# Mixture of depths on its chosen tokens alone, by indirect transfers, and a rotation without swapped columns

## What was changed

In the projections of layer 0 the weight columns are ordered on the host so that all even dims stand in one chunk of 128 columns and all odd ones in the other. The swapped copies and their matmuls are gone; VectorE multiplies each chunk by the cosine and by the sine table and makes a piece of each chunk from the two chunks' products. The queries of a batch are stored together, then the keys, in transfers of 32 partitions.

In the mixture of depths each token gets its rank among the scores. All eight tiles of a batch are scattered by rank to DRAM with indirect transfers, the first 512 rows are loaded back, and the block runs on them alone. Its 512 updates go to DRAM, and for each tile of tokens an indirect transfer fetches row `rank` if the token was chosen, otherwise row `rank - 512`, which the gate multiplies by zero. The gate is halved and the input taken once instead of doubled (and the norm's epsilon divided by four). The ranking compares scores ahead of a tile with "at least", the others with "above", and looks at ties in the tile's own 128 columns alone. The four batches are unrolled, with the engines' work interleaved by hand. Half of the last normalising pass moves to ScalarE. The split of the weights moves from VectorE to GpSimd.

```diff
-        for c in range(DC):
-            for kind in ("q", "k"):
-                for n in range(NBLK):
-                    jobs += [(kind, n, c, "dve"), (kind + "_swapped", n, c, "dve")]
+        for kind in ("q", "k"):
+            for n in range(NBLK):
+                for c in range(DC):
+                    jobs.append((kind, n, c, "dve"))
...
+            return (i % 2, 2 * (i // 4), i // 2 % 2) if layer == 0 else (i // 4, 2 * (i // 2 % 2), i % 2)
...
+                    if layer == 0:
+                        for c in range(DC):
+                            for g in range(NG):
+                                src = nat[32 * g:32 * g + 32, 2 * i:2 * i + 2, c, :].bitcast(F32)
+                                dst = qk_d[b, i, g, :, 32 * c:32 * c + 32, :].rearrange("m p t -> p m t")
+                                sp.dma_start(dst, src).then_inc(s_qkd[i], 16)
...
-                    if kind in ("q", "k", "q_swapped", "k_swapped"):
-                        w = int(kind.endswith("swapped"))
-                        nc.vector.tensor_tensor(out=rt[:, w, piece % 2, :], in0=src, in1=rope[:, w, i0 * BLK:(i0 + 1) * BLK],
-                                                op=ALU.mult).then_inc(s_pd, 1)
-                        if w:
-                            if piece >= 2:
-                                dve.wait_ge(s_nat, b * NNAT + piece - 1)
+                    if kind in ("q", "k"):
+                        blk = slice(i0 * BLK, (i0 + 1) * BLK)
+                        prod = turned[:, piece // 2 % 2]
+                        nc.vector.tensor_tensor(out=prod[:, i1, :], in0=src, in1=rope[:, 0, blk], op=ALU.mult)
+                        nc.vector.tensor_tensor(out=prod[:, 2 + i1, :], in0=src, in1=rope[:, 1, blk], op=ALU.mult).then_inc(s_pd, 1)
+                        if i1 == DC - 1:
                             dve.wait_ge(s_pd, b * NPJ_DVE + nd + 1)
-                            nc.vector.tensor_tensor(out=full_piece(piece), in0=rt[:, 0, piece % 2, :], in1=rt[:, 1, piece % 2, :],
-                                                    op=ALU.add).then_inc(s_full, 1)
-                            piece += 1
+                            for x, y, op in ((prod[:, 0, :], prod[:, 3, :], ALU.subtract), (prod[:, 1, :], prod[:, 2, :], ALU.add)):
+                                if piece >= 2:
+                                    dve.wait_ge(s_nat, b * NNAT + piece - 1)
+                                nc.vector.tensor_tensor(out=full_piece(piece), in0=x, in1=y, op=op).then_inc(s_full, 1)
+                                piece += 1
...
+            def score_row(b):
                 sp.wait_ge(s_scc, b + 1)
+                sp.dma_start(score_d[b].rearrange("(n p) -> n p", p=P), scT[:, b, :]).then_inc(s_scd[b], 16)
+                sp.wait_ge(s_scd[b], 16)
+                sp.dma_start(row[:, b, :], score_d[b].partition_broadcast(P)).then_inc(s_row[b], 16)
+            score_row(0)
+            score_row(1)
+            sp.dma_start(w1[:, :, :], W["m_w1"].rearrange("(c p) n -> p c n", p=P)).then_inc(s_wt, 16)
+            sp.dma_start(w2[:, :, :], W["m_w2"].rearrange("(c p) n -> p c n", p=P)).then_inc(s_wt, 16)
+            sp.dma_start(b1[:, :], W["m_b1T"]).then_inc(s_wt, 16)
+            sp.dma_start(b2[:, :], W["m_b2"].partition_broadcast(P)).then_inc(s_wt, 16)
+            score_row(2)
+            sp.dma_start(x[:, 3, :, :], x_in[3].rearrange("(n p) d -> p n d", p=P)).then_inc(s_x[3], 16)
+            def load_chosen(b):
+                sp.wait_ge(s_sorted[b], 16 * TT)
+                if b >= 2:
+                    sp.wait_ge(s_tr, 2 * (b - 2) + 2)
+                sp.dma_start(xs[b % 2][:, :, :], sorted_x[b][0:TOPK].rearrange("(n p) d -> p n d", p=P)).then_inc(s_xs[b], 16)
+            def store_update(b):
+                sp.wait_ge(s_u, NSEL * b + NSEL)
+                sp.dma_start(update_d[b].rearrange("(n p) d -> p n d", p=P), up[b % 2][:, :, :]).then_inc(s_ud[b], 16)
+            def store_result(b):
+                sp.wait_ge(s_y, HALF * b + HALF)
+                sp.wait_ge(s_ya, HALF * b + HALF)
+                sp.dma_start(x_out[b].rearrange("(n p) d -> p n d", p=P), z[b % 2][:, :, :]).then_inc(s_out[b], 16)
...
+            def sort(b, t):
+                if t == 0:
+                    pool.wait_ge(s_slot, b + 1)
+                nc.gpsimd.indirect_dma_start(out=sorted_x[b][:, :], out_offset=bass.IndirectOffsetOnAxis(ap=slot[:, b, t:t + 1], axis=0),
+                                             in_=x[:, b, t, :], in_offset=None).then_inc(s_sorted[b], 16)
+            def fetch_updates(b):
+                pool.wait_ge(s_back, b + 1)
+                pool.wait_ge(s_ud[b], 16)
+                if b >= 2:
+                    pool.wait_ge(s_out[b - 2], 16)
+                for t in range(TT):
+                    nc.gpsimd.indirect_dma_start(out=z[b % 2][:, t, :], out_offset=None, in_=update_d[b][:, :],
+                                                 in_offset=bass.IndirectOffsetOnAxis(ap=back[:, b, t:t + 1], axis=0)).then_inc(s_g[b][t // HALF], 16)
+            def low_hidden(b, f):
+                pool.wait_ge(s_gh, FC * b + f + 1)
+                nc.gpsimd.tensor_tensor(out=hidp[:, 1, f, :], in0=gelu[:, f % 4, :],
+                                        in1=hidp[:, 0, f, :].bitcast(F32), op=ALU.subtract).then_inc(s_gl, 1)
+            for n, (full, parts) in enumerate(((w1, w1p), (w2, w2p))):
+                pool.wait_ge(s_wh, n + 1)
+                nc.gpsimd.tensor_tensor(out=parts[:, 1, :, :], in0=full[:, :, :], in1=parts[:, 0, :, :].bitcast(F32), op=ALU.subtract).then_inc(s_wl, 1)
+                if n == 0:
+                    for t in range(TT):
+                        sort(0, t)
+            for f in range(FC):
+                low_hidden(0, f)
+                sort(1, f)
+            for t in range(TT):
+                sort(2, t)
+            for f in range(FC):
+                low_hidden(1, f)
+            fetch_updates(0)
+            for t in range(TT):
+                sort(3, t)
+            for b in range(2, NBATCH):
+                for f in range(FC):
+                    low_hidden(b, f)
+                fetch_updates(b - 1)
+            fetch_updates(NBATCH - 1)
...
+            ranked = [Steps(dve, s_rk, NR, b) for b in range(NBATCH)]
+            def count_ahead(b, t):
+                steps = ranked[b]
+                if t == 0:
+                    steps.did(nc.vector.memset(ahead[:, b, 0, 0:1], 0.0))
+                for kind, lo, hi in ((0, 0, t * P), (1, t * P, T), (2, t * P, t * P + P)):
+                    if lo == hi:
+                        continue
+                    if t:
+                        dve.wait_ge(s_rk, NR * b + steps.n - 2)
+                    if kind < 2:
+                        steps.did(nc.vector.tensor_scalar(hit[:, kind, lo:hi], row[:, b, lo:hi], sc[:, b, t:t + 1], 0.0,
+                                                          ALU.is_ge if kind == 0 else ALU.is_gt, ALU.add, accum_out=ahead[:, b, kind, t:t + 1]))
+                    else:
+                        steps.did(nc.vector.scalar_tensor_tensor(out=hit[:, 2, 0:P], in0=row[:, b, lo:hi], scalar=sc[:, b, t:t + 1],
+                                                                 in1=before[:, :], op0=ALU.is_equal, op1=ALU.mult, accum_out=ahead[:, b, 2, t:t + 1]))
+            def choose(b):
+                dve.wait_ge(s_row[b], 16)
                 for t in range(TT):
+                    count_ahead(b, t)
+                steps = ranked[b]
                 steps.settled()
+                steps.did(nc.vector.tensor_tensor(out=rank[:, b, :], in0=ahead[:, b, 0, :], in1=ahead[:, b, 1, :], op=ALU.add))
                 steps.settled()
+                steps.did(nc.vector.tensor_tensor(out=rank[:, b, :], in0=rank[:, b, :], in1=ahead[:, b, 2, :], op=ALU.add))
                 steps.settled()
+                nc.vector.tensor_copy(slot[:, b, :], rank[:, b, :]).then_inc(s_slot, 1)
+                steps.did(nc.vector.tensor_scalar(chosen[:, b, :], rank[:, b, :], float(TOPK), None, ALU.is_lt))
+                steps.settled()
+                steps.did(nc.vector.scalar_tensor_tensor(out=back_f[:, b, :], in0=chosen[:, b, :], scalar=float(TOPK), in1=rank[:, b, :],
+                                                         op0=ALU.mult, op1=ALU.add))
+                steps.settled()
+                steps.did(nc.vector.tensor_scalar(back_f[:, b, :], back_f[:, b, :], float(-TOPK), None, ALU.add))
+                steps.settled()
+                nc.vector.tensor_copy(back[:, b, :], back_f[:, b, :]).then_inc(s_back, 1)
                 dve.wait_ge(s_sig, b + 1)
+                steps.did(nc.vector.scalar_tensor_tensor(out=gate[:, b, :], in0=chosen[:, b, :], scalar=0.5, in1=sig[:, b, :],
+                                                         op0=ALU.mult, op1=ALU.mult))
                 steps.settled()
                 steps.end()
...
+            scores(0)
+            score_row(0)
```

(144 more changed lines are left out.)

308 lines of the change are left out of this document (114 added, 194 removed).

## The program it belongs to

```python
# layer 0, attention: every head has 16 dims; even and odd dims are rotated as pairs
q = rope(x @ wq); lat = x @ w_down; k = rope(lat @ wk_up); v = lat @ wv_up
# rope: out[0::2] = x1 * cos - x2 * sin;  out[1::2] = x1 * sin + x2 * cos
...
# layer 0, mixture of depths: S = 1024, k = 512
scores = jnp.einsum('bsd,d->bs', hidden_states, w_router)
top_scores, top_idx = jax.lax.top_k(scores, k)
weights = jax.nn.sigmoid(top_scores)
selected = jnp.take_along_axis(hidden_states, top_idx[:, :, None], axis=1)
h = jax.nn.gelu(jnp.einsum('bkd,df->bkf', selected, W1) + b1)
processed = jnp.einsum('bkf,fd->bkd', h, W2) + b2
output = hidden_states.at[top_idx].add(weights[:, :, None] * processed)
x = layernorm(hidden_states + output)
```

## The kernel as it stood

| what | us |
|---|---|
| time, median of 3 runs | 2439.8 (2431.82 to 2447.58) |
| the profiled execution: time, span | 2448.24, 2446.6 |
| TensorE busy in the span | 1983.0 (81%) |
| VectorE busy | 1320.5 (54%) |
| ScalarE busy | 1012.0 (41%) |
| GpSimd busy | 492.3 (20%) |
| mean granted TensorE clock | 0.898 |
| mixture of depths: first result tile's bias add, last store issued | at 858.8, at 1086.4 |

### One profiled run, no edit

One profiled execution on the slowest core, in us unless ns is written; L12 is line 12 of the kernel. 1 busy time (PEld: TensorE's weight loads), 2 busy tenths in 40 slices (PEclk: granted clock), 3 DMA queues, 4 the chain that ended last, 5 costly groups with the idle time before them and its releaser, 6 DMA issues. The chain is left out here.

```text
span 2446.6 us, 31178 instructions
## 1 busy us (share of the span) xinstructions
PE 1983.0 (81%) x11090; PEld 1344.8 (55%) x11090; DVE 1320.5 (54%) x2086; ACT 1012.0 (41%) x2122; POOL 492.3 (20%) x441
## 2 busy tenths in 40 slices
PE   7947999999986687748755999999999464999990
PEld 3424565555643576645533556565554263888880
DVE  3546777767762566654544776766664251222225
ACT  2312766666663444314220665666666210111111
POOL 2330001001011443223230211312223216000005
PEclk9976999999998788878975999999999756999995
DMA  6777332333300211025768343353340244656534
GB/s 186 201 196 129 71 70 53 79 81 88 78 22 22 88 43 43 26 70 179 239 197 144 64 81 80 67 120 73 83 89 19 91 152 147 200 187 199 190 126 142
DMA packets 156622, 269.88 MB, mean 110 GB/s; under 512 B 16865, under 2 KB 95617, under 8 KB 156513
## 3 DMA queue, kind: packets, MB, share of 16 engines
q1 hardware_dynamic: 143168, 235.53, 36.1%
q0 software_dynamic: 7632, 24.91, 3.3%
q10 hardware_dynamic: 5712, 8.00, 1.7%
HBM read 176.10 MB, written 89.67 MB: 109 GB/s over the span
## 5 line engine op out<-in xcount | busy, mean ns | idle before, releaser
L769 ACT ACTIVATE at_probs<-at_bank 128x512 f32<-128x512 f32 (+3 forms) x1536 | 695.0, 493 | 474.5 <-PE at_bank L925 453.5
L814 DVE TENSOR_REDUCE at_mx<-at_bank 128x2 f32<-128x1024 f32 (+3 forms) x640 | 695.8, 1115 | 249.8 <-PE at_bank L885 151.2
L925 PE MATMUL at_bank<-at_qst,at_kst 128*128 128x512 f32 (+3 forms) x1536 | 528.5, 393 | 44.8 <-DMA at_qst<-at_sh 31.3
L885 PE MATMUL at_bank<-at_kst,at_qst 126*128 126x512 f32 (+3 forms) x1536 | 422.8, 374 | 87.2 <-DMA at_qst<-at_page 33.0
L925 PEld LDWEIGHTS at_bank<-at_qst,at_kst 128*128 128x128 f32 x1536 | 272.0, 190 | 321.7 <-ACT at_probs L769 254.0
L885 PEld LDWEIGHTS at_bank<-at_kst,at_qst 126*128 126x128 f32 x1536 | 265.8, 201 | 150.3 <-issue 64.3
L940 PE MATMUL at_bank<-at_probs,at_vaug 128*32 128x512 f32 (+3 forms) x3072 | 328.7, 500 | 0.7
L722 POOL TENSOR_SCALAR at_xr<-at_xr,at_mv,at_rstd 128x256 f32<-128x256 f32 x64 | 77.1, 1217 | 589.4 <-DVE at_rstd L802 589.4
L736 POOL TENSOR_SCALAR_AFFINE_SELECT at_probs<-at_probs 128x512 f32<-128x512 f32 x128 | 81.2, 634 | 505.2 <-ACT at_probs L769 505.2
L1370 ACT ACTIVATE moe_hid<-moe_bank,moe_small 128x256 f32<-128x256 f32 x92 | 38.6, 471 | 338.1 <-PE moe_bank L1563 338.1
L1563 PE MATMUL moe_bank<-moe_xsT,moe_w 128*128 128x256 f32 x736 | 165.4, 384 | 1.2 <-DVE moe_xsT L1472 1.2
(11 more groups left out here) (181 smaller groups left out, 1922.2 us busy)
## 6 DMA issues: line engine op xcount, KB each, us to landing
qk_parts<-pj_nat SPq DMA_DIRECT2D x64, 512.0 KB, 5.5
moe_w<-e_w1T SPq DMA_DIRECT2D x23, 1024.0 KB, 5.5
moe_w<-e_w2T SPq DMA_DIRECT2D x23, 1024.0 KB, 5.5
v_parts<-pj_values SPq DMA_DIRECT2D x8, 2048.0 KB, 9.7
at_qst<-qk_parts SPq DMA_DIRECT2D x64, 256.0 KB
at_kst<-qk_parts SPq DMA_DIRECT2D x64, 256.0 KB
at_vaug<-v_parts SPq DMA_DIRECT2D x26, 512.0 KB, 6.6
pj_xin<-x POOLq DMA_DIRECT2D x10, 1024.0 KB, 10.1
```

The lines of the kernel that those rows point to most:

```text
L769: nc.scalar.activation(probs[:, s % 3, j, off:], bank[:, e % 3, off:], ACT.Exp, scale=SCALE).then_inc(s_ex, 1)
L814: nc.vector.tensor_reduce(out=into, in_=src[:, :, 0:nj * w].rearrange("p b (n w) -> p b n w", n=nj), axis=AX.X, op=ALU.max).then_inc(s_rd, 1)
L885: ins = nc.tensor.matmul(dst[:, par, a * w:a * w + w], qst[G % NBUF][0:RMAX, j, qt * P:(qt + 1) * P], kst[G % NBUF][0:RMAX, j, c * BLK:c * ...
L925: nc.tensor.matmul(bank[:, e % 3, off:], kst[G % NBUF][:, j, kt * P:(kt + 1) * P], qst[G % NBUF][:, j, qb * BLK + off:(qb + 1) * BLK], sta ...
```

## Forecast, written ahead of the run

TensorE was taken to bound both stages before, then VectorE and DMA in the projections and GpSimd in the mixture. 2440 - 18 (projections) - 97 (mixture, net) = 2325 us; likeliest 2335 for a lower clock, 8 in 10 between 2300 and 2375.

## On the chip

Change in run time: -4.2%.

The changed kernel takes 2341.95 us (median of four runs, 2334.61 to 2342.73), the kernel before 2441.07 us beside it: a ratio of 0.9581, 95% interval [0.9558, 0.9605]. The profiled execution has a span of 2341.1 us (before: 2446.6) and a mean granted TensorE clock of 0.882 (before: 0.898).

| stage, us | before | after | saved |
|---|---|---|---|
| projections, layer 0 | 161.5 | 147.2 | 14.3 |
| attention, layer 0 (untouched) | 630.8 | 632.5 | -1.7 |
| mixture of depths | 301.0 | 209.8 | 91.2 |
| of it: lead, to the first hidden matmul | 24.8 | 56.2 | -31.4 |
| of it: stretch, to the end of the last update | 261.4 | 116.6 | 144.8 |

The account below looks back on a forecast made before the run.

Parts of the forecast that it names:

- TensorE bounds both stages before: Both changed stages: TensorE busy 32.24 of 35 us in a projection batch, 51.4 of 67 us in a mixture batch.
- GpSimd is the next floor, at 32 us a batch: Mixture of depths: 8 subtractions, 11 us, plus 16 indirect transfers, 21 us; 32 us a batch instead of 67.
- The lead: 28 us more forecast: Before the first projection into the hidden layer: two rankings, a scatter and a reload give back about 28 us.
- The ranking's price of 1.8 us a tile: Mixture of depths: VectorE's ranking goes from 1591 + 1279 ns to about 1.8 us a tile, 14 us a batch.
- The tail: 15 us more forecast: Behind the last update: the last fetch, normalisation and store give back about 15 us.
- The projections: 18 us forecast: Layer 0 projections: 11 us a batch leave TensorE; VectorE and DMA traffic become the floor, 30 to 31 us a batch.
- The allowance for the clock: Whole kernel: TensorE's gaps may lower its granted clock, so the likeliest case is 2335 us instead of the summed 2325.
- The strongest way to the other side: Both stages: TensorE at 1.2 GHz, engines' waits no longer overlap, about 2470 us; chance 0.02 for slower by over 1%.

## Review

### Why the prediction was right, and where its steps were off

**The outcome, and its main cause.** The forecast was 2335 us with a range of 2300 to 2375, and 2342 us was measured. The main cause is that the block of the mixture of depths runs on 512 of 1024 tokens: TensorE is busy for 102.3 us in its stretch instead of 206.3. Halving the block alone in the old loop, with the old ranking and no indirect transfers, took the kernel from a ratio of 0.9933 to 0.9646 (70 us); giving the changed kernel its full matmul work back took it from 0.9581 to 0.9850 (66 us). By the length of the stage in the traces the two are 65.6 and 68.5 us. The rotation is worth 16 us (2430.3 us with it alone). The rest is what the new schedule and the new ranking bring, net of the longer lead and tail: 16 us by time with half the matmul work and 20 us with the full work (2405.7 us). By the stage's length it is 29 us (238.8 to 209.8) and 26 us (304.4 to 278.3). The difference is no more than what layer 1, the same code, varies by from profile to profile (1339.5 to 1353.3 us), and the intervals of the ratios are 6 to 8 us to either side. By time the three add up to about the 100 us measured.

**TensorE bounds both stages before: right for the projections, half right for the mixture.** The forecast read TensorE's work in a mixture batch (51.4 of 67 us) as the part that would halve. It did: 102.3 us of TensorE time in four batches instead of 206.3. But TensorE had waited for a quarter of that batch, for VectorE's bias adds and GELU's banks, and in the old loop half the work gave a batch of 48.5 us, not half of 65. The other 19 us a batch came with the new order of work, which also moves two rankings of some 17 us each out of the stretch into the lead. The new comparisons themselves bring little: with half the block the old ranking costs 2.20 us a tile, the new one 2.13.

**"GpSimd is the next floor, at 32 us a batch": the step that failed, though its size nearly fits.** A batch takes 29.2 us. The sum charged all 64 transfers to the four batches, but 18 of them (the first batch's scatter, the last fetches) lie outside the stretch: 46 transfers at 1.27 us and 32 subtractions at 1.29 us make 100 us of 116.6, which is 25 us a batch and not 32. And GpSimd is not alone there. With its indirect transfers replaced by plain ones the stretch fell to 100.2 us, of which TensorE filled 96.5; with two thirds of TensorE's products left out it fell only to 105.3. Two chains of 100 and 105 us make 117 together: in the changed kernel GpSimd waits 25.0 us for ScalarE's high parts, which wait for TensorE, and only 15.9 us with TensorE's products cut. So the floor was priced too high, the waits between the engines were not priced at all, and that the two nearly cancel is luck. With plain transfers the whole kernel took 2318.8 us, 28 us less, and its stage was 23 us shorter: that is what the indirect transfers cost.

**The lead: 28 us more forecast, 31.4 measured.** The forecast put two rankings, a scatter and a reload ahead of the first hidden matmul; two rankings at its price of 14 us are the 28 us already. With plain transfers the lead stayed at 55.8 us (56.2 with indirect ones): the scatter and the reload hide behind the second ranking, which VectorE does before it makes the low features. VectorE's two rankings set the lead, and 4.0 + 4.6 us of them are one short comparison each that waited out a 4.5 us subtraction on GpSimd. The ranking's price of 1.8 us a tile came out as 2.13; with the comparisons for ties at their median of 0.346 us it would be 1.73. With the weights' split on VectorE the long comparisons are gone, the first rank is ready 4 us earlier and, with the split's own time on VectorE, the lead is 53.7 us.

**The tail: 15 us more forecast, 22.2 measured.** The last fetch (eight transfers, 10 us) and a normalisation that has nothing beside it were named. The fetch's wait for the update to be stored (6.8 us) was not, and it is nearly the whole difference. With plain transfers the tail is 30.9 instead of 37.0 us.

**The projections: 18 us forecast, 14.3 measured in the trace, 16 in time.** The saving of a batch came out as forecast, 4.4 us against 4.5: from the first copy of the latent in one batch to that in the next it is 33.5 us before and 29.1 after (the forecast's 35 was the length of the stretch it read). But only three such intervals lie in the stage, not four; what lies behind the fourth batch's mark shrank by 2.5 us (41.2 to 38.8), and the first mark comes 1.4 us later. The reason given, VectorE's products and sums and the DMA traffic as the floor, is not shown. VectorE has 16 products and 8 sums a batch, 14.9 us of 31, and the DMA engines' share is 0.83; with eight of these 24 instructions left out (no sine products) a batch is still 28.3 us. VectorE's sums are also cheaper than the 1079 ns of before: 688 ns, since they no longer run beside GpSimd's subtractions. TensorE's clock fell to 0.89 in these batches from 1.00, so its 21 us of work took 25.4.

**The allowance for the clock: spent in part.** 10 us were added for TensorE's gaps. In the mixture's stretch the granted clock did not fall (0.88 to 0.89); in the projections it did. The allowance in truth covered the lead, the tail and the projections, whose errors add to about 14 us against a stretch that saved 4.8 us more than forecast. That is luck as well. The strongest way to the other side, 1.2 GHz throughout both stages, did not come about.

### What to carry to other kernels

When half the work of an engine goes away, price the stage by taking each engine's work out in turn, and do not expect the higher of two nearly equal floors to be the answer: here 100 and 105 us gave 117, a ninth above the higher one. This is one case, not a rule. An order that keeps TensorE fed pays twice: the same matmuls took 184.8 us of busy time at a clock of 0.99 and 206.3 at 0.88. Before long elementwise work is moved to GpSimd, look at which VectorE instructions run beside it, those with two inputs in SBUF above all, and whether they stand on the path. And before an instruction's time is taken as its price, look at what ran beside it: the old ranking's 2.87 us a tile were 2.20 with half of GpSimd's subtractions gone.

### What the runs showed of the hardware

- A VectorE instruction with two SBUF inputs waits for a GpSimd instruction that reads SBUF, however short it is itself: 128 columns took 4.34 and 4.94 us instead of 0.34, each until a 4.5 us subtraction on GpSimd ended. With plain transfers one of 8 columns took 4.49 us. The sum of two products in the projections before the change took 1309 ns in the median beside GpSimd, and 688 ns in the changed kernel. The single-input comparisons, which also write a count (0.33 to 1.28 us by their size), did not lengthen. The Trainium skill states this: "SBUF — State Buffer", section "Who interferes with whom", says that a DVE instruction with two SBUF inputs contends with a GpSimd instruction that reads SBUF. The trace agrees, and the run with the splits on VectorE, where no two-input comparison ahead of the first hidden matmul is over 0.35 us, confirms it.
- Some instructions with one tensor input and no count lengthen too. In the changed kernel two conversions of 128x8 numbers took 1.88 and 1.89 us, each until a subtraction on GpSimd ended, and 0.17 to 0.22 us elsewhere. With one product of three an addition of a constant to 128x8 numbers took 10.55 us, until eight subtractions in a row had ended, and 0.17 us in the shortest case.
- It goes the other way as well: with the splits on VectorE two indirect transfers took GpSimd 2.53 and 1.86 us instead of 0.96.
- Issuing an indirect transfer of 128 rows takes GpSimd 0.95 to 0.99 us and a gap of 0.3 us, in both directions and in two stages. It lengthened no VectorE instruction in the second ranking until the subtraction came.
- Layer 1, the same code in all nine profiles, took between 1339.5 and 1353.3 us. Differences under about 14 us between two profiles are therefore read by stage here, and not from the whole span.
